# Opening of a conditioned-convolution transformer reordered across engines; ten output-product pieces moved ahead of two value products

**Profile.** One profiled execution on the slowest core, in us unless ns is written; L12 is line 12 of the kernel. 1 busy time (PEld: TensorE's weight loads), 2 busy tenths in 40 slices (PEclk: granted clock), 3 DMA queues, 4 the chain that ended last, 5 costly groups with the idle time before them and its releaser, 6 DMA issues.

```text
span 987.0 us, 15987 instructions
## 1 busy us (share of the span) xinstructions
PE 948.4 (96%) x6776; PEld 709.6 (72%) x6776; DVE 556.1 (56%) x951; ACT 232.8 (24%) x452; POOL 469.7 (48%) x425
## 2 busy tenths in 40 slices
PE   5899998999999999999999999999989999899997
PEld 2337896877888778887788888847857777446954
DVE  7866747647376573855738744254148969302432
ACT  4602103220222112221111310110161666400010
POOL 7943638497374964748647542301223545220300
PEclk9999999999999999999999999999999999999999
DMA  5792101211012110021100862396460000082002
GB/s 140 167 246 90 59 1 43 75 44 54 2 43 75 43 54 11 34 75 43 54 33 12 207 157 75 77 231 145 151 235 1 3 2 3 2 170 65 4 1 85
DMA packets 36303, 74.30 MB, mean 75 GB/s; under 512 B 13508, under 2 KB 22276, under 8 KB 33156
## 3 DMA queue, kind: packets, MB, share of 16 engines
q1 hardware_dynamic: 35896, 72.89, 26.5%
q10 hardware_dynamic: 336, 0.39, 0.1%
HBM read 66.26 MB, written 7.01 MB: 74 GB/s over the span
## 4 chain that ended last, share of the span: by engine, by line
PE 74%; DVE 9%; POOL 8%; ACT 4%; issue 2%; DMA 1%; SPq 0%; POOLq 0%; DVEq 0%; ACTq 0%
PE ps L1233 14%; PE ps L1165 14%; PE ps L1026 8%; PE ps L1528 6%; PE ps L1310 5%; PE ps L1179 4%; POOL w_lo L2438 3%; DVE arena L2090 3%; ACT acts L1575 2%; PE ps L1451 2%; PE ps L1210 1%; DVE arena L2087 1%; PE ps L1072 1%; PE ps L1453 1%; PE ps L1452 1%
## 5 line engine op out<-in xcount | busy, mean ns | idle before, releaser
L2553 POOL TENSOR_TENSOR arena<-arena 128x512 f32<-128x512 f32 x80 | 103.6, 1296 | 123.0 <-DVE arena L2090 122.9
L1165 PE MATMUL ps<-xt_hi,w_hi 128*128 128x512 f32 x320 | 127.7, 399 | 5.8 <-POOL w_lo L2438 2.7
L1165 PE MATMUL ps<-xt_lo,w_hi 128*128 128x512 f32 x320 | 125.8, 393 | 0.0
L1165 PE MATMUL ps<-xt_hi,w_lo 128*128 128x512 f32 x320 | 124.9, 390 | 0.0
L2090 DVE TENSOR_TENSOR arena<-ps,rope 64x512 f32<-64x512 f32 x160 | 110.2, 689 | 2.2
L2108 DVE TENSOR_TENSOR fresh<-ps,fresh 128x512 f32<-128x512 f32 x56 | 38.7, 691 | 119.7 <-PE ps L1233 119.6
L1233 PE MATMUL ps<-h_hi,wo_lo 128*128 128x512 f32 x224 | 82.1, 395 | 1.6 <-POOL wo_lo L2560 1.6
L1233 PE MATMUL ps<-h_hi,wo_hi 128*128 128x512 f32 x224 | 82.8, 400 | 0.0
L1233 PE MATMUL ps<-h_lo,wo_hi 128*128 128x512 f32 x224 | 81.9, 396 | 0.0
L1165 PEld LDWEIGHTS ps<-xt_hi,w_hi 128*128 128x128 f32 x320 | 60.0, 188 | 24.4 <-DVE arena L2090 4.8
L1675 ACT ACTIVATE h_hi<-ps 128x512 fp32r<-128x512 f32 x64 | 33.1, 604 | 185.9 <-PE ps L1210 185.9
(11 more groups left out here) (343 smaller groups left out, 1946.6 us busy)
## 6 DMA issues: line engine op xcount, KB each, us to landing
acts<-in_w_o_dram SPq DMA_DIRECT2D x8, 1024.0 KB, 5.0
arena<-in_a_wo_dram SPq DMA_DIRECT2D x8, 1024.0 KB, 5.7
arena<-kernel_rows SPq DMA_DIRECT2D x11, 512.0 KB, 12.3
acts<-in_w_qkv_dram SPq DMA_DIRECT2D x3, 1792.0 KB, 7.1
acts<-in_w_qkv_dram SPq DMA_DIRECT2D x4, 1280.0 KB, 6.5
w_l<-kernel_rows SPq DMA_DIRECT2D x10, 512.0 KB, 11.3
arena<-level_rows SPq DMA_DIRECT2D x3, 1024.0 KB, 21.2
stream<-in_x_dram SPq DMA_DIRECT2D x4, 512.0 KB, 6.7
```

Of the source, the lines that this page charges most:

```text
L1165: last = pe.matmul(ps[:, bank, :], w[:, r, cols], x, start=(r == 0 and n == 0), stop=(r == R - 1 and n == 2))
L2553: pool.tensor_tensor(qk[:, chunk, half * HALF:(half + 1) * HALF], rot[:, k % 2, 0, :], rot[:, k % 2, 1, :], ALU.add).then_inc(s_rope, 1)
```

**Old kernel.**

| | before |
|---|---|
| median of 3 runs | 988.12 us (987.51 to 989.71) |
| the profiled execution, its own time | 988.84 us |
| its span in the profile | 987.0 us |
| TensorE busy | 948.4 us, 96% of the span |
| VectorE busy | 556.1 us, 56% |
| GpSimd busy | 469.7 us, 48% |
| ScalarE busy | 232.8 us, 24% |
| share of TensorE in the chain of waits that ended last | 74% |

**Task.**

```python
# x: (B=32, C=32, L=512), style: (32, 64); one conditioning stack:
for i, typ in enumerate(('same', 'upsample', 'same', 'downsample')):
    s = style @ mod_w[i].T + mod_b[i]
    weight = SCALE * w[i] * s[:, None, :, None]
    weight = weight * rsqrt(sum(weight ** 2, axis=(2, 3)) + EPS)[:, :, None, None]
    x = conv_or_blurred_resampling_conv(x, weight, typ) + b[i]
# the program:
x = x + L0_attn(L0_cond(x, style));   x = x + L0_ffn(L0_cond2(x, style))
x = x + L1_attn(L1_cond(x, style));   x = x + L1_ffn(L1_cond2(x, style))
```

**Change tried.** In the opening: the DMA of the modulation weights is issued ahead of that of the styles, and the modulation biases, the tap factors and the input scales get semaphores of their own, so that TensorE waits for weights and styles alone and GpSimd for the factors alone. On VectorE, `layer_biases` comes four tiles later, `tile_scales` of nets 1 to 3 comes behind four tiles, and the level steps come later too, on TensorE and VectorE alike; `turn_levels` comes behind `kernel_first(2)`. The tap sums go from VectorE to GpSimd; the copies of the input scales, the doubling of one bias, the scaling of `edge` and one of the two zero fills of a kernel part go from VectorE and GpSimd to ScalarE; the other zero fill and one memset change places on GpSimd. Reciprocals are taken for two layers in one instruction. Behind the first demodulation sum, TensorE does five products of ones that nothing reads. In the attention of layer 1, five of the eight groups of output tiles 0 and 1 are computed ahead of `pv(5)` and `pv(6)`.

```diff
def _(sp):
+            sp.dma_start(modw[:, :, :], a["modw"]).then_inc(s_mod, 16)
             sp.dma_start(style, a["style"]).then_inc(s_mod, 16)
-            sp.dma_start(modw[:, :, :], a["modw"]).then_inc(s_mod, 16)
-            sp.dma_start(modb[:, :], a["modb"]).then_inc(s_mod, 16)
-            sp.dma_start(factor[:, :, :], a["factor"]).then_inc(s_setup, 16)
+            sp.dma_start(modb[:, :], a["modb"]).then_inc(s_modb, 16)
+            sp.dma_start(factor[:, :, :], a["factor"]).then_inc(s_factor, 16)
             for r in range(R):
...
-        N_SETUP = 16 * 3
+        N_SETUP = 16 * 2
...
-            pe.wait_ge(s_mod, 48)
+            pe.wait_ge(s_mod, 32)
             for nets, cols in ((slice(0, LAYER), slice(0, P)), (slice(LAYER, NET * LAYER), slice(P, NET * P))):
...
             demod((0,), 4)
+            for _ in range(5):
+                pe.matmul(ps[:, COMPOSE - 1, 0:P], ones[:, :], ones[:, :], start=True, stop=True)
...
+                if n == 0:
+                    pe.wait_ge(s_scales, 1)
                 pe.wait_ge(s_levelc, n + 1)
...
             kernel_second(1)
+            kernel_first(1)
             level_step(0)
-            kernel_first(1)
+            kernel_third(2)
             level_step(1)
-            kernel_third(2)
+            kernel_second(2)
             level_step(2)
-            kernel_second(2)
+            kernel_first(2)
             turn_levels()
-            kernel_first(2)
             kernel_third(3)
...
+                def out_tile(n, groups):
+                    half, r_out = n // 4, n % 4
+                    for i in groups:
+                        last = pe.matmul(ps[:, OUT1[n], :], wcomb[:, i, r_out, :],
+                                         latent(i)[:, half * HALF:(half + 1) * HALF], start=(i == 0), stop=(i == 7))
+                    return last
+
                 latent_queries(0)
...
                         queries(i + 2, range(5))
+                    if i == 6:
+                        pe.wait_ge(s1_rot, 64)
+                        pe.wait_ge(s1_lat, 16)
+                        pe.wait_ge(s1_head, 10)
+                    if i >= 6:
+                        out_tile(i - 6, range(5))
                     if i:
...
-                def out_tile(n, groups):
-                    half, r_out = n // 4, n % 4
-                    for i in groups:
-                        last = pe.matmul(ps[:, OUT1[n], :], wcomb[:, i, r_out, :],
-                                         latent(i)[:, half * HALF:(half + 1) * HALF], start=(i == 0), stop=(i == 7))
-                    return last
-
                 pe.wait_ge(s_pull, SOFT0 + 16)
...
                         pv(7)
-                    out_tile(n, range(7))
+                    out_tile(n, range(0 if n >= 2 else 5, 7))
                 pe.wait_ge(s1_head, 16)
...
+            def input_scales(ns):
+
+                act.wait_ge(s_sq, min(ns.start, 1) + 1)
+                s4 = sval[:, :, :].rearrange("p (n l) b -> p n l b", l=LAYER)
+                act.activation(in_scale[:, ns, :], s4[:, ns, 0, :], ACT.Copy)
+                for h in range(2):
+                    rows, samples = slice(h * C, (h + 1) * C), slice(h * HB, (h + 1) * HB)
+                    last = act.activation(mid_in[rows, ns, :], s4[rows, ns, 0, samples], ACT.Copy)
+                last.then_inc(s_inscale, 1)
+
             third, first, second = placements()
+            zero = stream[:, 0, 0:1].broadcast_to([P, (R - 1) * SPAN])
+            act.activation(kernel_parts[0][2][:, SPAN:], zero, ACT.Copy).then_inc(s_hzero, 1)
+            input_scales(slice(0, 1))
             act.wait_ge(s_demod, 1)
...
             for n, nets in enumerate((slice(0, 1), slice(1, 2), slice(2, NET))):
+                if n == 1:
+                    act.wait_ge(s_setup, N_SETUP)
+                    act.activation(cbias[:, :, 1], cbias[:, :, 1], ACT.Copy, scale=2.0)
+                    act.wait_ge(s_demod, 2)
+                    roots(slice(1, NET), 7)
+                    input_scales(slice(1, NET))
                 act.wait_ge(s_zero, min(n, 1) + 1)
...
                 place_taps(nets, third, same_taps(2))
-                if n == 1:
-                    act.wait_ge(s_demod, 2)
-                    roots(slice(1, NET), 7)
                 act.wait_ge(s_up, n + 1)
...
                 place_taps(nets, first, same_taps(0))
+            act.wait_ge(s_scales, 1)
+            act.activation(edge[:, :, :], mid_bias[:, :, 1, :], ACT.Copy, scale=-0.125)
             act.wait_ge(s_level, 4)
...
             dve.memset(ones[:, :], 1.0)
-            ch.link(dve.memset(ssq, 0.0))
-            dve.memset(eps[:, :], CONV_EPS).then_inc(s_const, 1)
...
             zero_stream_pads()
+            ch.link(dve.memset(ssq, 0.0))
+            dve.memset(eps[:, :], CONV_EPS).then_inc(s_const, 1)
             dve.memset(e_all[:, :, 0:1], 0.0)
...
                 ch.link(dve.transpose(sval[:, of].rearrange("p n b -> p (n b)"), ps[:, bank, ns.start * P:ns.stop * P]))
+                dve.wait_ge(s_modb, 16)
                 ch.link(dve.tensor_tensor(sval[:, of], sval[:, of],
...
                 dve.wait_ge(s_sqrt, min(ns.start, 1) + 1)
-                ch.link(dve.reciprocal(d4[:, ns, 2, :], d4[:, ns, 2, :]))
+                ch.link(dve.reciprocal(d4[:, ns, 2:4, :], d4[:, ns, 2:4, :]))
                 last = dve.scalar_tensor_tensor(mid_scale[:, ns, 2, :], d4[:, ns, 2, :], CONV_SCALE, s4[:, ns, 3, :],
...
+            def second_scales(ns):
+                ch.mark(dve.scalar_tensor_tensor(mid_scale[:, ns, 1, :], s4[:, ns, 1, :], CONV_SCALE, s4[:, ns, 2, :],
+                                                 ALU.mult, ALU.mult))
+                if ns.start:
+                    ch.wait()
+
             def tile_scales(ns):
-                dve.tensor_copy(in_scale[:, ns, :], s4[:, ns, 0, :])
-                for layer in range(2):
-                    last = dve.reciprocal(d4[:, ns, layer, :], d4[:, ns, layer, :])
-                dve.scalar_tensor_tensor(mid_scale[:, ns, 1, :], s4[:, ns, 1, :], CONV_SCALE, s4[:, ns, 2, :],
-                                         ALU.mult, ALU.mult)
-                ch.link(last)
+                ch.link(dve.reciprocal(d4[:, ns, 0:2, :], d4[:, ns, 0:2, :]))
                 ch.link(dve.scalar_tensor_tensor(mid_scale[:, ns, 0, :], d4[:, ns, 0, :], CONV_SCALE, d4[:, ns, 1, :],
                                                  ALU.mult, ALU.mult))
-                for h in range(2):
-                    last = dve.tensor_copy(mid_in[h * C:(h + 1) * C, ns, :],
-                                           in_scale[h * C:(h + 1) * C, ns, h * HB:(h + 1) * HB])
-                ch.link(last)
...
                 dve.wait_ge(s_setup, N_SETUP)
-                ch.mark(dve.reciprocal(d4[:, :, 3, :], d4[:, :, 3, :]))
-                ch.link(dve.tensor_scalar(cbias[:, :, 1], cbias[:, :, 1], 2.0, None, ALU.mult))
+                dve.wait_ge(s_inscale, 2)
                 dve.tensor_scalar(mid_scale[:, :, 3, :], d4[:, :, 3, :], CONV_SCALE, None, ALU.mult)
                 for k in range(3):
-                    ch.mark(dve.tensor_tensor(mid_bias[:, :, k, :], nexts[k],
-                                              cbias[:, :, k].unsqueeze(2).broadcast_to([P, NET, B]), ALU.mult))
-                ch.wait()
-                dve.tensor_scalar(edge[:, :, :], mid_bias[:, :, 1, :], -0.125, None, ALU.mult).then_inc(s_scales, 1)
-
-            def tap_sums():
-                taps = wrep.rearrange("p (n l) k c -> p n l k c", l=LAYER)[0:C, :, 1:4]
-                ch.link(dve.tensor_tensor(wsum_f[0:C], taps[:, :, :, 0, :], taps[:, :, :, 1, :], ALU.add))
-                dve.tensor_tensor(wsum_f[0:C], wsum_f[0:C], taps[:, :, :, 2, :], ALU.add).then_inc(s_levelc, 1)
+                    last = dve.tensor_tensor(mid_bias[:, :, k, :], nexts[k],
+                                             cbias[:, :, k].unsqueeze(2).broadcast_to([P, NET, B]), ALU.mult)
+                last.then_inc(s_scales, 1)
...
                     dve.wait_ge(s_cmp, k + 1)
+                    if t == 8 and net < 2:
+                        dve.wait_ge(s_inscale, net + 1)
                     if t == 8 and net >= 2:
...
             turn_taps(slice(0, 1))
+            second_scales(slice(0, 1))
             first_scales(slice(0, 1))
-            tile_scales(slice(0, 1))
-            turn_taps(slice(1, 2))
             scaled_tiles(0, range(4))
             styles(slice(1, NET), 7)
+            tile_scales(slice(0, 1))
             scaled_tiles(0, range(4, 6))
+            turn_taps(slice(1, 2))
+            scaled_tiles(0, range(6, 8))
             turn_taps(slice(2, NET))
-            scaled_tiles(0, range(6, 8))
             first_scales(slice(1, NET))
             scaled_tiles(0, range(8, 13))
+            second_scales(slice(1, NET))
+            scaled_tiles(1, range(4))
             tile_scales(slice(1, NET))
-            scaled_tiles(1, range(4))
+            scaled_tiles(1, range(4, 8))
```

(23 more changed lines are left out.)

**Outcome.** Run time went down by 1.2%.

The changed kernel takes 976.78 us (median of 4 runs, 975.2 to 978.29) beside 988.91 us for the kernel before (4 runs, 987.51 to 990.84): a ratio of 0.9882, 95% interval 0.9861 to 0.9902, or 12.1 us less. The profiled execution of the changed kernel took 978.29 us with a span of 976.5 us; TensorE is busy for 950.4 us of it.

The account below looks back on a forecast made before the run. The prediction took TensorE to bound the kernel, so closing its idle time pays: 7.8 us in the opening plus 4.7 us in layer 1's attention, 12.5 off 988.1, less one for overlap, gives 976.5 us, range 972.5 to 981.5.

Parts of the forecast that it names:

- The opening: TensorE's set-up ahead of the first convolution: gains of 3.2, 1.1, 1.9 and 1.6 us, 7.8 us in sum.
- its first term: GpSimd's tap blending starts 3.2 us earlier; ScalarE's placing and TensorE's first second-stage product go with it: 3.2 us.
- VectorE's scales and sums ahead of the tiles: In set-up, tile scales move behind the tiles, 1.1 us; bias and tap sums stop holding up four tiles, 1.9 us.
- The clock in the opening: Eight set-up products took 5.24 us after waits, 3.60 before; without the waits the clock should not fall: 1.6 us.
- The late attention: Layer 1 attention: moved pieces fill 3.4 us of value-product waits; 0.8 us of head copying stays exposed; gain 4.7 us.
- The feared returns: Later-turned levels delay the first convolution by 7.8 us, the last value product waits out 4.7 us: 990 us; slower 0.03.
- The 1 us taken off for imperfect overlap: Whole kernel: 1 us deducted from the summed gain of 12.5 us because the gains may overlap imperfectly.

**Why the prediction came out right, and where its steps were off.**

The forecast was 976.5 us and the kernel took 976.78. The main cause is that two stretches of TensorE waiting were closed, each worth about half: with the moved output products alone the kernel took 981.77 us (7.4 us less than the kernel before in the same batch), with the new opening alone 983.54 us (5.7 us less). The forecast added 7.8 us for the opening and 4.7 us for the late attention and took 1 us off. That it came so close is partly luck: the opening came out 1.8 us smaller than forecast and the late attention 1.6 us larger.

1. **The opening: 7.8 us forecast, 6.0 us at the first product that applies the composed kernels, 5.7 us in the time of the opening alone.** The step that was mis-sized is its first term, 3.2 us for GpSimd's earlier start, of which 1.1 us arrived. GpSimd did start 3.3 us earlier (6.07 for 9.41 us), but `kernel_first(0)`, the last tiles of the first net, starts only 1.9 us earlier (23.76 for 25.63). The four tiles ahead of the taps that GpSimd's blending feeds ran slowly: they took 6.31 us, 5.50 before, where the same work takes 3.70 later. Their passes came 0.85 us apart at first and 0.43 later, and in both traces full rate came only at about 16.5 us after the start of the span. So the first tiles bound `kernel_second(0)`, and no longer ScalarE's placing. The five unread products behind the first demodulation sum do not change that: without them the tiles took 6.24 us and the kernel 977.17. Behind `kernel_third(1)`, the first tiles of the second net, 1.1 us of the 1.9 were left (it ended at 33.61 for 34.70 us). Those tiles read rows that GpSimd makes, and GpSimd waited for VectorE's scales and began them at 27.50 us, as before (27.58). The first half of them was done at 29.56 us and TensorE began the tiles at 29.65, after 0.46 us of idling whose releaser the trace does not name; their eight passes took 3.96 us for 3.70.

2. **VectorE's scales and sums ahead of the tiles: 1.1 and 1.9 us forecast, about 1.3 and 2.1 found.** The waits are gone from the trace. `kernel_second(1)` starts 2.4 us earlier (33.45 for 35.80), 1.3 more than the tiles ahead of it ended earlier. From there to `kernel_first(1)` it takes 5.7 us for 8.3, of which 0.4 us is a bias step that now comes behind. How much of this is the place of the bias steps was measured: with them back in their old places and the rest of the change kept, `kernel_first(1)` started at 41.27 us (44.06 before, 39.19 with the change), the first applied product at 80.52 (84.87 and 78.83), and the kernel took 978.3 us. The place is thus worth 1.7 us of the 6.0. The other 4.3 us came with the rest of the opening, VectorE's shorter list and GpSimd's earlier start among it; no run takes the shorter list alone.

3. **The clock in the opening: 1.6 us forecast, 1.5 found.** In the kernel before, the granted clock fell to half behind two waits of 1.1 and 0.8 us, and the eight products of `kernel_first(1)` took 5.24 us. With unread products in those waits, which closed nothing, they took 3.67 and the first applied product came 1.7 us earlier. But waits of this size do not decide it alone: with the bias steps back in their old places TensorE waited 1.02 and 0.81 us there, and the same products took 3.67 us. The Trainium skill ("TensorE: Matmul & The Clock Gate", Part 1 on the clock gate) says that the array's clock is gated by recent activity, 1.2 GHz when it idles and 2.4 GHz when busy; the trace of the kernel before agrees, with a mean granted clock of 0.55 between 45.0 and 47.5 us, behind those two waits.

4. **The late attention: 4.7 us forecast, 6.3 found in the trace.** The stretch from value product 4 to value product 7 took 41.7 us before and 35.4 us after, with the same TensorE work in it. The wait for probabilities (3.4 us) and the wait for heads (2.1 us) went to 0.8 us in all, as forecast. The missing 1.6 us had been read as work: behind a wait of 1.49 us the clock fell, 32 value products took 1.71 us that take 1.08 at full clock, and two groups of 32 score products took 1.95 and 1.23 us that take 1.1. Filling the waits so that the clock did not fall left the stretch at 41.4 us, with a new 1.4 us wait for the next probabilities. So the size of the gap was what the softmax chain needed beyond TensorE's work at full clock, and not the sum of the waits the profile lists.

5. **The feared returns did not come.** The forecast's strongest objection was that both gains return as later waits. The later turning of the levels did not delay the first convolution (the first applied product kept its 6.0 us), and the last value product still found its probabilities ready: no wait is shown for it.

6. **The 1 us taken off for imperfect overlap** had a counterpart that was not foreseen. In the profiled execution of the changed kernel the clock fell once, at 144 us, behind waits of 1.1, 0.5 and 0.4 us that both kernels have, and the stretch to the late attention took 2.0 us longer. That the opening causes this fall is not shown: it stood in all three traces first taken with the new opening and in none of the three with the old one, but with the bias steps back there was no fall at all, and with unread products at these waits it came at 724 us and the time (977.81 us) did not drop. Nor does it come in every execution: of the changed kernel's four, two had a mean granted clock of 1.00 (975.2 and 976.69 us) and two 0.996 and 0.997 (978.29 and 976.86 us), where none of the 22 executions of the kernel before beside the experiments was above 0.996. What decides where a fall comes is open.

**What to carry to other kernels.**

Independent products that are ready early are best placed ahead of the waits of a dependent chain, and the size of that gain is the whole stretch less the work in it at full clock, not the sum of the listed waits: slow products behind a wait hide part of the gap. When an upstream engine is freed earlier, check which other condition of the next stage comes last then; here a 3.3 us earlier start became 1.9 us at the first net's last tiles and 1.1 behind the next ones. In a setup phase, put what nobody needs yet behind the work that TensorE is waiting for: that place alone was worth 1.7 us here. Work can also be taken from a busy helper engine; what that alone gave was not measured.

**What the runs showed of the hardware.**

- VectorE instructions between SBUF tiles took longer while GpSimd worked on large tiles. One 128x128 tensor_scalar took 0.95 us while GpSimd ran four 128x512 products back to back (35.19 to 39.31 us, in the run with the bias steps back), and 0.22 us in the changed kernel (at 40.50 us), where GpSimd was at products of 128x192; three 128x128 products took 2.72 and 1.08 us. The Trainium skill ("SBUF — State Buffer", section "SBUF: two separate sides") says that GpSimd and a VectorE operation with two SBUF inputs or in a two-port mode share one port pair, that whichever starts first holds it for the whole instruction, and that the other fully blocks; the durations agree with that, though no run here took GpSimd's products away or shows the mode of the tensor_scalar.
- Short waits in a row were followed by half clock in some places and not in others. Behind 1.1 and 0.8 us in the opening the clock fell in the kernel before, and behind 1.02 and 0.81 us at the same place it did not when the bias steps were put back. The same waits of the layer 0 attention were followed by a fall in the changed kernel's trace and by none in the trace of the kernel before.
- The first 128x512 tiles of a launch ran at about half rate (passes 0.85 us apart, 0.43 later). Full rate came between 14.8 and 16.9 us after the start of the span in the eight traces, at 15.9 us in the changed kernel without the 2.3 us of unread products ahead of them and at 14.8 to 16.8 us in the four traces with them, while the profile's granted clock reads 1.00 there. Why they are slow is open.
